# A graph network kernel: the edges' three fields in one table, the keys stored chunk by chunk

## The chip, the core and the metric

The kernel runs on one core of a Trainium2 chip. The time is the device time of one execution, in microseconds (us). The core has five engines with an instruction queue each: PE (TensorE, matrix products), DVE (VectorE), ACT (ScalarE), POOL (GpSimd) and SP (SyncE, which here only issues DMAs). They meet through semaphores. DMAs issued by one of them run on the core's 16 DMA engines.

## The reference

The inputs are 3125 nodes with 128 features and 100,000 edges (`src`, `dst`, `edge_weight`), sorted by `dst`. Two graph layers follow each other, each on the normalised and rectified rows:

```python
# layer 0, on h = relu(layernorm(x)); 8 heads of 16
h = layer_norm(feat, ln1_g, ln1_b)
fh, ft, fe = (h @ W.T for W in (W_head, W_tail, W_ent))
e = einsum('ehd,xhd->eh', leaky_relu(fh[src] * ft[dst], 0.2), attn)
e = e * log(in_degree)[dst] / 16
a = softmax of e over the edges of one dst
f = fe
for _ in range(5):
    f = 0.85 * segment_sum(f[src] * a, dst) + 0.15 * fe
rst = f + feat
x = x + (relu(layer_norm(rst, ln2_g, ln2_b) @ W_ff1.T + b_ff1) @ W_ff2.T + b_ff2 + rst)
# layer 1, on h = relu(layernorm(x)): three normalised convolutions with self loops
h = relu(conv(h, W0, b0)); h = relu(conv(h, W1, b1)); x = x + conv(h, W2, b2)
```

## The kernel before

**Items and groups.** The edges stand in 782 tiles of 128. The nodes are cut in 25 buckets of 125. An item is one tile together with one bucket, so that all its edges that count end in that bucket; there are 806, padded to 816. Four items are a group, four groups (slots k = 0 to 3) one turn of a loop, so a pass over all edges is 51 turns and 204 groups. Items are numbered turn by turn, but their order in the edge list is by 16 chunks of 51: item r x 16 + c is the r-th of chunk c.

**Start.** SP loads `dst` twice, copies `src`, `dst` and `edge_weight` to three DRAM tensors `sorted_src`, `sorted_dst`, `sorted_edge_weight` (782 rows of 128 words each), loads `x` and then the weights and biases (L504). DVE counts the buckets' bounds from `dst` and whether the edges are in order; if they weren't, a branch would sort them and write the three tensors anew. With these inputs the branch isn't taken. SP raises `edges_sorted` when it is past that branch, which stands behind its loads. PE transposes the weights (L925 to L929) and DVE copies them (L1335 to L1337). DVE then normalises `x`.

**Items' rows.** Once the tile of each item is known (`item_t`), POOL gathers the three fields of all items: KB = 7 times three indirect DMAs (L670), each of 128 rows of 512 B. DVE waits for all of them (`rows_in`) between the two parts of its second layernorm, at L1351, and makes local `dst`, `src` and the keys (L1351 to L1355). The keys (`dst` x 32 + bucket, one number an edge) go to DRAM (L529, `item_key_d`, one row of 128 an item). PE transposes the fields (L939).

**Score pass.** POOL gathers rows of 1024 B of `tab_he` for the four items of a group (L680), SP stores half of what came to `edge_fe` (L558), DVE multiplies, applies the slope and sums by head (L1395 to L1404) and builds one-hot rows (L1145), PE transposes these (L982), ACT copies the transposes (L783), PE multiplies them by the tails of the bucket (L989), and ACT stages the next indices for POOL (L746). That staging waits for the store of the group that had the slot before, and ACT takes its instructions in order, so the copy L783 of the next group stands behind that wait.

**What stands between the turns of the score pass.** After turn 14 (WIN_GATHER_AT) POOL gathers the fields again, for 11 x 128 items of windows of five nodes (L691, 33 indirect DMAs). DVE works on them before turn 22, PE and ACT turn them at turn 26, and SP stores them at turn 31 (L543, `cols_d`). At turn 33 (KEY_LOAD_AT) SP loads the keys, each chunk to eight partitions (one a head): 16 DMAs of 50 rows and 16 of the last row (L550, L553, `key` and `key_last`). They stand ahead of that turn's stores on SP. DVE uses the keys from turn 36 on.

**Then** come four scans for the softmax, five rounds of message passing over `edge_fe` and `tab_f`, the feed-forward part and the three convolutions.

Of the kernel before, what the change touches and what calls it, by code (L numbers as in the profile page):

```python
# [33 lines left out]
P = 128  # L34
N_NODES = 3125
N_EDGES = 100000
F = 128
# [76 lines left out]
def gnn_stack(nc, a, out):  # L114
    ctx = ExitStack()
    with ctx:
# [6 lines left out]
        def dram(name, shape, dt=F32):  # L123
# [117 lines left out]
        row_raw = [U[:, k * KB * P:(k + 1) * KB * P].rearrange("p (k e) -> p k e", e=P) for k in range(3)]  # L241
        row_i = [row_raw[0].bitcast(I32), row_raw[1].bitcast(I32), row_raw[2]]
# [26 lines left out]
        win_rows = [U[:, k * WIN_ITEMS:(k + 1) * WIN_ITEMS] for k in range(3)] + [raw[:]]  # L269
        win_tmp = [U[:, 3 * WIN_ITEMS + k * WINDOWS:3 * WIN_ITEMS + (k + 1) * WINDOWS] for k in range(3)]  # L270
        assert 3 * WIN_ITEMS + 3 * WINDOWS <= 2 * NB * F and 3 * F + 2 * D_FF <= WIN_ITEMS
# [211 lines left out]
        def _(sp):  # L483

            in_rows = {n: a[n][0:TILES * P].rearrange("(p t) -> p t", p=P) for n in srt}
# [22 lines left out]
            with sp.If(sp.value_load(disorder[0:1, 0:1], min_val=0, max_val=TILES * P) != 0):  # L508
# [7 lines left out]
                for n, v in (("src", s_raw.bitcast(I32)), ("dst", s_digit.bitcast(I32)), ("edge_weight", dst_allw)):  # L516
                    sp.dma_start(srt[n].rearrange("t e -> (t e)").rearrange("(p t) -> p t", p=P),
                                 v).then_inc(edges_copied, 16)
                sp.wait_ge(edges_copied, 16 * 6)
            sp.sem_inc(edges_sorted, 1)  # L520
# [8 lines left out]
            sp.dma_start(item_key_d.rearrange("(k p) e -> p k e", p=P), row_f[1]).then_inc(key_out, 16)  # L529
# [6 lines left out]
            for r0, r1 in cut(0, WIN_OUT_AT, KEY_LOAD_AT, FULL_ITERS, ITERS):  # L536
                if r0 == WIN_OUT_AT:

                    sp.wait_ge(win_known, 1)
                    sp.dma_start(win_d.rearrange("(k p) -> p k", p=P), win_f[:, 0, :],  # L540
                                 allow_slow_non_contiguous=True).then_inc(win_out, 16)
                    sp.wait_ge(win_cols, 4)
                    sp.dma_start(cols_d, U[:, 0:3 * WIN_ITEMS]).then_inc(win_out, 16)  # L543
                if r0 == KEY_LOAD_AT:

                    sp.wait_ge(key_out, 16)
                    sp.wait_ge(win_out, 32)
# [82 lines left out]
        def _(pool):  # L630
# [1014 lines left out]
```

## Time and profile before

| | us |
|---|---|
| median of three runs (lowest, highest) | 7711.03 (7701.76, 7712.64) |
| the profiled execution | 7684.18 |
| its span in the profile | 7682.0 |
| busy PE, DVE, POOL, ACT | 4338.9, 3895.8, 4129.5, 417.4 |
| score pass (gathers of tab_he begin at 158.06) | about 158 to 1573 |

Numbers in brackets behind an instruction are the time that its engine sat idle before it and what released it. "remote" and "another core or an unknown queue" stand for a release that the profile can't name. SPq and POOLq are the issuing queues.

### The profile page before, as it was taken

Reading aid. Unit: us, or ns where it says so; the run is one execution under the profiler, and the core shown is the slowest. Engines: PE = TensorE matmul, PEld = TensorE weight load, DVE = VectorE, ACT = ScalarE, POOL = GpSimd, SP = SyncE. Lnnn points to the kernel's source line nnn. Section 1 sums busy time; section 2 is a strip of 40 time slices with the busy share of each in tenths; the row PEclk is TensorE's granted clock in tenths of the full one; section 3 lists DMA queues with packets and bytes.
Section 4 is the critical chain, followed back from the end, with each engine's and each line's share of the span. In section 5 each row is a group of like instructions: output and inputs, shape, how many; then the busy total and the mean of one; then the engine's idle time right before and its main releaser. Section 6 shows DMA issues by size and latency. Waiting matters only on the chain.

```text
span 7682.0 us, 96654 instructions
## 1 busy us (share of the span) xinstructions
PE 4338.9 (56%) x19868; PEld 3743.1 (49%) x19869; DVE 3895.8 (51%) x8771; ACT 417.4 (5%) x1409; POOL 4129.5 (54%) x4109
## 2 busy tenths in 40 slices
PE   4544534516677777755555544555554555554799
PEld 1433434415566666744444433444443444443699
DVE  7554545677745555435555534555543555553411
ACT  0111101110000000000000000000000000000100
POOL 2566657611066666656666666666665666666000
PEclk9555555558955555555555555555555555555899
DMA  2333454405522222222222212222222222222376
GB/s 64 108 115 111 124 127 125 124 23 154 159 62 63 63 63 63 58 54 64 63 64 64 65 50 65 64 65 64 64 61 55 63 65 64 64 64 51 149 270 238
DMA packets 540070, 671.65 MB, mean 87 GB/s; under 512 B 102862, under 2 KB 425131, under 8 KB 529996
## 3 DMA queue, kind: packets, MB, share of 16 engines
q0 software_dynamic: 143584, 320.73, 15.8%
q1 hardware_dynamic: 393026, 345.94, 14.6%
q10 hardware_dynamic: 3418, 4.48, 0.2%
q8 instruction: 18, 0.29, 0.0%
q14 instruction: 24, 0.20, 0.0%
HBM read 511.17 MB, written 160.80 MB: 87 GB/s over the span
## 4 chain that ended last, share of the span: by engine, by line
another core or an unknown queue 28%; DVE 24%; PE 19%; issue 18%; DVEq 4%; DMA 3%; POOL 2%; SPq 1%; ACT 1%; ACTq 0%; POOLq 0%; PEldq 0%; PEld 0%
PE ps L1101 6%; DVE gap L1180 5%; DVE U L1205 4%; PE ps L876 4%; DVE U L1145 3%; PE ps L888 3%; DVE gap L1164 2%; PE ps L989 2%; DMA U<-edge_fe 2%; POOL U L680 2%; DVEq L1164 1%; DVE gap L1168 1%; DVEq L1180 1%; DVE gap L1160 1%
## 5 line engine op out<-in xcount | busy, mean ns | idle before, releaser
L680 POOL DMA_INDIRECT U<-tab_f,stage x3224 | 3197.0, 992 | 2100.9 <-issue 950.5
L888 PE MATMUL ps<-U 128*125 128x128 f32 x8160 | 2130.8, 418 | 458.7 <-DVE U L1205 233.3
L888 PEld LDWEIGHTS ps<-U 128*125 128x125 f32 x8160 | 1731.2, 300 | 667.7 <-issue 667.2
L876 PE MATMUL ps<-gap 128*128 128x125 f32 x2816 | 842.8, 453 | 1742.1 <-DVE gap L1168 1010.8
L876 PEld LDWEIGHTS ps<-gap 128*128 128x128 f32 x2816 | 657.5, 324 | 1927.7 <-DVE gap L1168 1097.6
L1180 DVE SCALAR_TENSOR_TENSOR gap<-gap,U,ps 128x125 f32<-128x125 f32 x1408 | 487.8, 346 | 1856.3 <-remote 1572.1
L680 POOL DMA_INDIRECT U<-tab_he,stage x806 | 839.5, 1042 | 597.9 <-ACT stage L746 283.0
L1145 DVE TENSOR_TENSOR U<-dloc,iota_p 128x500 f32<-128x500 f32 x1225 | 835.1, 682 | 577.7 <-DMA U<-tab_f,stage 517.6
L989 PE MATMUL ps<-U 125*128 x1632 | 421.6, 440 | 669.2 <-ACT U L783 409.9
L989 PEld LDWEIGHTS ps<-U 125*128 125x128 f32 x1632 | 362.6, 327 | 728.8 <-issue 728.8
L1205 DVE TENSOR_TENSOR U<-U,ex_it 128x512 f32<-128x512 f32 x1020 | 705.9, 692 | 0.0
L746 ACT COPY stage<-src_it 128x4 int32 (+1 forms) x1023 | 195.1, 194 | 5466.1 <-remote 2812.0
L885 PEld LDWEIGHTS ps<-w_it,U 128*125 128x125 f32 x1632 | 438.6, 329 | 99.5 <-issue 99.2
L1395 DVE TENSOR_TENSOR U<-U,ps 128x512 f32<-128x512 f32 x204 | 140.7, 690 | 585.8 <-remote 372.8
L885 PE MATMUL ps<-w_it,U 128*125 x1632 | 362.5, 291 | 64.2 <-DVE U L1145 34.3
L1158 DVE TENSOR_TENSOR gap<-U,iota_p 128x256 f32<-128x256 f32 x704 | 301.3, 428 | 162.8 <-DVE gap L1180 50.1
L1164 DVE TENSOR_SCALAR gap<-iota_p,U,raw 128x5 f32<-128x5 f32 x1408 | 336.4, 308 | 0.3 <-issue 0.2
L1168 DVE TENSOR_TENSOR gap<-gap 128x250 f32<-128x250 f32 x704 | 296.3, 421 | 24.5
L982 PE MATMUL ps<-ident,U 128*125 128x128 f32 x816 | 230.3, 437 | 47.5 <-DVE U L1145 47.5
L982 PEld LDWEIGHTS ps<-ident,U 128*125 128x125 f32 x816 | 191.7, 325 | 65.1 <-DVE U L1145 61.0
L1597 DVE TENSOR_TENSOR U<-ps,gap 128x125 f32<-128x125 f32 x75 | 21.7, 289 | 380.8 <-PE ps L1101 380.8
L1101 PE MATMUL ps<-ex_it,U 125*128 125x125 f32 x1500 | 171.5, 274 | 2.2 <-DVE ex_it L1591 2.2
(241 smaller groups left out, 2463.4 us busy)
## 6 DMA issues: line engine op xcount, KB each, us to landing
adj<-gap SPq DMA_DIRECT2D x1408, 64.0 KB
edge_fe<-U SPq DMA_DIRECT2D x204, 256.0 KB
U<-edge_fe SPq DMA_DIRECT2D x204, 256.0 KB, 3.0
U<-tab_f,stage POOLq DMA_INDIRECT x3224
ex_it<-adj SPq DMA_DIRECT2D x30, 1600.0 KB, 6.2
U<-adj SPq DMA_DIRECT2D x30, 1600.0 KB, 6.2
fe_a<-adj SPq DMA_DIRECT2D x15, 1600.0 KB, 6.2
U<-tab_he,stage POOLq DMA_INDIRECT x806
```

What stands on the lines that cost most here:

```text
L680: pool.indirect_dma_start(to[:, k, j, :], None, table, bass.IndirectOffsetOnAxis(ap=stage[:, k, j:j + 1], axis=0)).then_inc(got[k], 16)
L876: mm = nc.tensor.matmul(ps[:, 7 * BANK + j * CELL:7 * BANK + (j + 1) * CELL], hot_p[:, k % 2, j, :], prod[:, k % 2, j, :], start=True, sto ...
L885: nc.tensor.matmul(ps[0:BN, bass.ds(b + W_SUMS, 1)], hot[:, k, j, :], w_it[:, bass.ds(r * PER_ITER + (k * G + j), 1)], start=False, stop=F ...
L888: mm = nc.tensor.matmul(ps[0:BN, bass.ds(b * F, F)], hot[:, k, j, :], ga[:, k, j, :], start=False, stop=False, skip_group_check=True)
L982: t = nc.tensor.transpose(bank(k % 2)[0:BN, j * P:(j + 1) * P], hot[:, k, j, :], ident[:])
L989: mm = nc.tensor.matmul(bank(2 + k % 2)[:, j * F:(j + 1) * F], hot_t[:, k % 2, j, :], nb_pad[0:BN, bass.ds(b, 1), :].rearrange("p b f -> p ...
L1101: mm = nc.tensor.matmul(bank(u, BN).rearrange("p (w d) -> p w d", d=WN), rows_[0:BN, b, :], cells[:, :, b, :], start=(b == 0), stop=(b == ...
L1145: return v.tensor_tensor(to[:, (k + ahead) % SLOTS], dloc[:, bass.ds(item_of(r, k, ahead), G)].unsqueeze(2).to_broadcast([P, G, BN]), iota ...
L1164: v.tensor_scalar(hot_d[:, k % 2, j, :], iota_bn[:, 0:WN], win_dd[:, bass.ds(win_item(s, r, k, j), 1)], win_w[:, bass.ds(win_item(s, r, k, ...
L1168: v.tensor_tensor(prod[:, k % 2].rearrange("p j (b d) -> p j b d", d=WN), hot_bk[:, k % 2].unsqueeze(3).to_broadcast([P, BG, NB, WN]), hot ...
L1180: ins = v.scalar_tensor_tensor(out=win_acc[:, k, j, 0:CELL], in0=before, scalar=win_same[:, bass.ds(win_item(s, r, k, j), 1)], in1=ps[:, 7 ...
L1205: v.tensor_tensor(rows_, rows_, by, ALU.mult).then_inc(msgs_ready, 1)
```

## The change

The three fields are written to one table, `sorted`, of 782 rows with `src`, `dst` and `edge_weight` side by side (three DMAs, each writing 512 B of every row of 1536 B). The items' rows come by 7 gathers of 1536 B a row in place of 21 of 512 B, the windows' by 11 in place of 33. What reads the fields does so through views with a stride of 384 words. The keys are stored by chunk (eight DMAs), so that a chunk's 50 rows are one run of 25,600 B in DRAM, and are loaded by 16 DMAs of one run a partition and 16 short ones, alternating. The windows' columns now go to DRAM by three DMAs.

```diff
-        srt = {n: dram("sorted_" + n, (TILES, P), d)
-               for n, d in (("src", I32), ("dst", I32), ("edge_weight", F32))}
+        FIELDS = ("src", "dst", "edge_weight")
+        srt = dram("sorted", (TILES, len(FIELDS), P), I32)
+        plain = [dram("sorted_" + n, (TILES, P), I32) for n in FIELDS]
-        item_key_d = dram("item_key_d", (KB * P, P))
+        item_key_d = dram("item_key_d", (CHUNKS, KB * P // CHUNKS, P))
...
-        row_raw = [U[:, k * KB * P:(k + 1) * KB * P].rearrange("p (k e) -> p k e", e=P) for k in range(3)]
-        row_i = [row_raw[0].bitcast(I32), row_raw[1].bitcast(I32), row_raw[2]]
+        row_all = U[:, 0:3 * KB * P].bitcast(I32).rearrange("p (k n) -> p k n", k=KB)
+        row_i = [row_all[:, :, n * P:(n + 1) * P] for n in range(2)]
+        row_w = U[:, 0:3 * KB * P].rearrange("p (k n) -> p k n", k=KB)[:, :, 2 * P:3 * P]
...
-            for n in srt:
-                sp.dma_start(srt[n].rearrange("(a t) e -> a (t e)", a=2),
-                             a[n][0:TILES * P].rearrange("(a n) -> a n", a=2)).then_inc(edges_copied, 16)
+            for k, n in enumerate(FIELDS):
+                of = a[n] if n != "edge_weight" else a[n].bitcast(I32)
+                sp.dma_start(srt[:, k, :], of[0:TILES * P].rearrange("(t e) -> t e", e=P)).then_inc(edges_copied, 16)
...
-            sp.dma_start(item_key_d.rearrange("(k p) e -> p k e", p=P), row_f[1]).then_inc(key_out, 16)
+            steps = P // CHUNKS
+            for n in range(steps):
+                sp.dma_start(item_key_d.rearrange("c (k n) e -> n c k e", n=steps)[n],
+                             row_f[1][n * CHUNKS:(n + 1) * CHUNKS]).then_inc(key_out, 16)
...
-                    sp.dma_start(cols_d, U[:, 0:3 * WIN_ITEMS]).then_inc(win_out, 16)
+                    for n in range(3):
+                        sp.dma_start(cols_d[:, n * WIN_ITEMS:(n + 1) * WIN_ITEMS].rearrange("p (k e) -> p k e", e=P),
+                                     win_to[n]).then_inc(win_out, 16)
...
-                    chunks = item_key_d.rearrange("(r c) e -> c r e", c=CHUNKS)
                     for c in range(CHUNKS):
-                        sp.dma_start(key[c * HEADS:(c + 1) * HEADS, :].rearrange("p (r e) -> p r e", e=P),
-                                     chunks[c, 0:CI - 1].partition_broadcast(HEADS)).then_inc(key_in, 16)
-                    for c in range(CHUNKS):
+                        own = item_key_d[c].rearrange("r e -> (r e)")
+                        sp.dma_start(key[c * HEADS:(c + 1) * HEADS, :],
+                                     own[0:KEY_MAIN].partition_broadcast(HEADS)).then_inc(key_in, 16)
                         sp.dma_start(key_last[c * HEADS:(c + 1) * HEADS, :],
-                                     chunks[c, CI - 1].partition_broadcast(HEADS)).then_inc(key_in, 16)
+                                     own[KEY_MAIN:L].partition_broadcast(HEADS)).then_inc(key_in, 16)
...
+            tiles = srt.rearrange("t n e -> t (n e)")
             for k in range(KB):
-                for name, to in zip(("src", "dst", "edge_weight"), row_i):
-                    pool.indirect_dma_start(to[:, k, :], None, srt[name],
-                                            bass.IndirectOffsetOnAxis(ap=item_t[:, k:k + 1], axis=0)).then_inc(rows_in, 16)
+                pool.indirect_dma_start(row_all[:, k, :], None, tiles,
+                                        bass.IndirectOffsetOnAxis(ap=item_t[:, k:k + 1], axis=0)).then_inc(rows_in, 16)
...
             for k in range(KW):
-                for name, to in zip(("src", "dst", "edge_weight"), (win_rows[0], win_rows[2], win_rows[3])):
-                    to = to[:, k * P:(k + 1) * P]
-                    pool.indirect_dma_start(to if name == "edge_weight" else to.bitcast(I32), None, srt[name],
-                                            bass.IndirectOffsetOnAxis(ap=win_t[:, k:k + 1], axis=0)
-                                            ).then_inc(win_rows_in, 16)
+                pool.indirect_dma_start(win_all[:, k, :].bitcast(I32), None, tiles,
+                                        bass.IndirectOffsetOnAxis(ap=win_t[:, k:k + 1], axis=0)).then_inc(win_rows_in, 16)
```

The waits' counts follow (for instance `rows_in` for 7 DMAs, `win_out` for 4, `key_out` for 8). Three places of the order show it. On SP at the start, before the change, with the shape of each DMA behind its name (outer count first):

```order
L486 DMA U<-in_dst 128x782
L487 DMA U<-in_dst 128x782
L489 DMA sorted_src<-in_src 16x6256
L489 DMA sorted_dst<-in_dst 16x6256
L489 DMA sorted_edge_weight<-in_edge_weight 16x6256
L491 DMA h<-in_x 125x25x128
L504 DMA raw<-in_L_gnn_W_head 128x128
```

and after it:

```order
L492 DMA U<-in_dst 128x782
L493 DMA U<-in_dst 128x782
L496 DMA sorted<-in_src 782x128
L496 DMA sorted<-in_dst 782x128
L496 DMA sorted<-in_edge_weight 782x128
L497 DMA h<-in_x 125x25x128
L510 DMA raw<-in_L_gnn_W_head 128x128
```

The copies keep their place ahead of `x` and the weights, and have 782 rows of 128 words where they had 16 of 6256. On SP inside the score pass, from the end of turn 30 to turn 33, before the change:

```order
L540 DMA win_d<-win_f 128x11x1
L543 DMA cols_d<-U 128x4224
L555 UNCONDITIONAL_BRANCH
L555 ISA
L558 ISA
L558 DMA edge_fe<-U 128x4x128
...
L550 DMA U<-item_key_d 8x50x128 x16
L553 DMA key_last<-item_key_d 8x128 x16
```

and after it (the pair of L564 and L566 stands 16 times):

```order
L552 DMA win_d<-win_f 128x11x1
L556 DMA cols_d<-U 128x11x128
L556 DMA cols_d<-U 128x1408
L556 DMA cols_d<-U 128x11x128
...
L564 DMA U<-item_key_d 8x6400
L566 DMA key_last<-item_key_d 8x128
```

The store of the columns is three DMAs, and a load of the keys has one run a partition where it had 50. On POOL, the item gathers, then a turn of the score pass, before the change (the three L670 rows stand seven times):

```order
L670 DMA U<-sorted_src,item_t 128x128
L670 DMA U<-sorted_dst,item_t 128x128
L670 DMA U<-sorted_edge_weight,item_t 128x128
...
L674 UNCONDITIONAL_BRANCH
L674 ISA
L680 DMA U<-tab_he,stage 128x256 x4
```

and after it, with the window gathers behind the turns:

```order
L683 DMA U<-sorted,item_t 128x384 x7
L687 UNCONDITIONAL_BRANCH
L687 ISA
L693 DMA U<-tab_he,stage 128x256 x4
...
L702 DMA U<-sorted,win_t 128x384 x11
```

The gathers stand where they stood, with 384 words a row.

## Rows read from the trace of the kernel before

**Rows 1.** The page's costliest groups: busy us, mean ns | idle us before, releaser
```profile
L680 POOL DMA_INDIRECT U<-tab_he,stage x806 | 839.5, 1042 | 597.9 <-ACT stage L746 283.0
```
**Rows 2.** Busy time of L1395 by stretch: us, DVE busy (count), PEclk, DMA share, GB/s
```profile
543.00:647.00 104.00, 6.21 (x9) 0.50 0.32 93
647.00:1096.00 449.00, 48.96 (x71) 0.50 0.46 128
1096.00:1196.00 100.00, 6.20 (x9) 0.50 0.55 106
```
**Rows 3.** Timeline around the window gathers: start us, us, engine line
```profile
553.51 0.96 POOL L691 DMA_INDIRECT U<-sorted_src,win_t  x1 [0.30 <-issue]
...
564.37 0.69 DVE L1395 TENSOR_TENSOR U<-U,ps 128x512 f32<-128x512 f32 x1 [17.55 <-remote]
...
594.32 0.95 POOL L691 DMA_INDIRECT raw<-sorted_edge_weight,win_t  x1 [0.31 <-issue]
595.58 0.96 POOL L680 DMA_INDIRECT U<-tab_he,stage  x1 [0.30 <-issue]
...
597.27 0.69 DVE L1395 TENSOR_TENSOR U<-U,ps 128x512 f32<-128x512 f32 x1 [29.33 <-remote]
```
**Rows 4.** The chain that ended last, its long pieces: start us, us
```profile
546.79 28.76 another core or an unknown queue
576.25 31.50 another core or an unknown queue
...
1320.18 17.71 another core or an unknown queue
```
**Rows 5.** Timeline of SP's queue around the key loads, issues merged by line
```profile
1035.84 0.71 SPq L543 DMA_DIRECT2D cols_d<-U  x1
1049.56 36.54 SPq L558 DMA_DIRECT2D edge_fe<-U  x8
1086.36 51.51 SPq L550 DMA_DIRECT2D U<-item_key_d  x16
1137.92 8.05 SPq L553 DMA_DIRECT2D key_last<-item_key_d  x16
```
**Rows 6.** Waits from 1096 to 1196 us: waited for, us, times, longest
```profile
ACT stage L746 <- DMA edge_fe<-U: 48.2, 1, 48.2
DVE U L1395 <- PE ps L989: 40.5, 2, 40.3
```
**Rows 7.** Timeline of the start: start us, us, engine line
```profile
4.25 16.86 SPq L504 DMA_DIRECT2D raw<-in_L_gnn_W_head  x1
...
27.95 1.38 SPq L504 DMA_DIRECT2D b_gcn<-in_L_gnn_b  x3
...
35.95 1.06 PE L929 MATMUL ps<-ident,raw 128*128 128x128 f32 x4
...
41.69 1.21 POOL L670 DMA_INDIRECT U<-sorted_src,item_t  x1 [38.99 <-DVE item_t L1320]
...
42.72 0.56 DVE L1335 COPY w_qkv<-ps 128x384 f32<-128x384 f32 x1
...
83.40 0.96 POOL L670 DMA_INDIRECT U<-sorted_edge_weight,item_t  x1 [0.30 <-issue]
...
86.01 1.09 DVE L1351 TENSOR_TENSOR U<-U,item_f 128x896 f32<-128x896 int32 x1 [3.74 <-DMA U<-sorted_edge_weight,item_t]
```
**Rows 8.** DMA issues by line: KB each, median us from issue to landing
```profile
sorted_edge_weight<-in_edge_weight SPq DMA_DIRECT2D x1, 391.0 KB, 6.4
```
**Rows 9.** SP's DMA queue, 7124.2 to 7128.5 us: packets, MB, share of 16 engines
```profile
q1 hardware_dynamic: 160, 1.81, 99.1%
```
**Rows 10.** The same, 541 to 542 us, a store to edge_fe (128 rows)
```profile
q1 hardware_dynamic: 472, 0.24, 88.8%
```
**Rows 11.** The same, 130 to 139 us, a store to tab_he (125 rows)
```profile
q1 hardware_dynamic: 1915, 0.98, 35.9%
```
**Rows 12.** The same, 1127 to 1137 us, the key loads
```profile
q1 hardware_dynamic: 1300, 0.65, 61.7%
```

More of the change, by code:

```diff
@@ L266, in gnn_stack @@
         s_lower = sort_part(P)
-        win_rows = [U[:, k * WIN_ITEMS:(k + 1) * WIN_ITEMS] for k in range(3)] + [raw[:]]
+        win_all = U[:, 0:3 * WIN_ITEMS].rearrange("p (k n) -> p k n", k=KW)
+        win_src, win_dst, win_wt = (win_all[:, :, n * P:(n + 1) * P] for n in range(3))
+        win_bkt = U[:, 3 * WIN_ITEMS:4 * WIN_ITEMS].rearrange("p (k e) -> p k e", e=P)
+        win_rows = [win_src, win_bkt, win_dst, win_wt]
+        win_to = [win_src, win_bkt, win_dst, raw[:].rearrange("p (k e) -> p k e", e=P)]
         win_tmp = [U[:, 3 * WIN_ITEMS + k * WINDOWS:3 * WIN_ITEMS + (k + 1) * WINDOWS] for k in range(3)]
-        assert 3 * WIN_ITEMS + 3 * WINDOWS <= 2 * NB * F and 3 * F + 2 * D_FF <= WIN_ITEMS
+        assert 4 * WIN_ITEMS <= 2 * NB * F and 3 * WIN_ITEMS + 3 * WINDOWS <= 2 * NB * F and 3 * F + 2 * D_FF <= WIN_ITEMS
         cols_at = 2 * NB * F
@@ L483, in _ @@
         def _(sp):
-            in_rows = {n: a[n][0:TILES * P].rearrange("(p t) -> p t", p=P) for n in srt}
+            in_rows = {n: a[n][0:TILES * P].rearrange("(p t) -> p t", p=P) for n in FIELDS}
             sp.dma_start(dst_all, in_rows["dst"]).then_inc(dst_in, 16)
             sp.dma_start(dst_next, a["dst"][1:TILES * P + 1].rearrange("(p t) -> p t", p=P)).then_inc(dst_in, 16)
-            for n in srt:
-                sp.dma_start(srt[n].rearrange("(a t) e -> a (t e)", a=2),
-                             a[n][0:TILES * P].rearrange("(a n) -> a n", a=2)).then_inc(edges_copied, 16)
+            for k, n in enumerate(FIELDS):
+                of = a[n] if n != "edge_weight" else a[n].bitcast(I32)
+                sp.dma_start(srt[:, k, :], of[0:TILES * P].rearrange("(t e) -> t e", e=P)).then_inc(edges_copied, 16)
             sp.dma_start(h0[0:BN], nodes_of(a["x"])).then_inc(x_in, 16)
@@ L515, in _ @@
                 sp.wait_ge(sort_split, 1)
-                for n, v in (("src", s_raw.bitcast(I32)), ("dst", s_digit.bitcast(I32)), ("edge_weight", dst_allw)):
-                    sp.dma_start(srt[n].rearrange("t e -> (t e)").rearrange("(p t) -> p t", p=P),
-                                 v).then_inc(edges_copied, 16)
+                for k, v in enumerate((s_raw, s_digit, dst_allw)):
+                    sp.dma_start(plain[k].rearrange("t e -> (t e)").rearrange("(p t) -> p t", p=P),
+                                 v.bitcast(I32)).then_inc(edges_copied, 16)
                 sp.wait_ge(edges_copied, 16 * 6)
+                for k in range(len(FIELDS)):
+                    sp.dma_start(srt[:, k, :], plain[k]).then_inc(edges_copied, 16)
+                sp.wait_ge(edges_copied, 16 * 9)
             sp.sem_inc(edges_sorted, 1)
@@ L793, in _ @@
                 act.wait_ge(win_turned, n + 1)
-                nc.scalar.copy(win_rows[n], ps[:, 4 * BANK:4 * BANK + WIN_ITEMS]).then_inc(win_cols, 1)
+                nc.scalar.copy(win_to[n], ps[:, 4 * BANK:4 * BANK + WIN_ITEMS].rearrange("p (k e) -> p k e", e=P)
+                               ).then_inc(win_cols, 1)
             score_groups(WIN_TURN_AT, ITERS)
             act.wait_ge(key_free, 1)
-            act.wait_ge(win_out, 32)
+            act.wait_ge(win_out, 64)
             for n in range(-(-CI // BPB)):
@@ L819, in _ @@
             act.dma_start(x_sb[0:BN], nodes_of(a["x"])).then_inc(x_again, 16)
-            act.wait_ge(win_out, 32)
+            act.wait_ge(win_out, 64)
             act.dma_start(wrow, win_d.partition_broadcast(P)).then_inc(wrow_in, 16)
@@ L934, in _ @@
             pe.wait_ge(rows_ready, 2)
-            for v, rows_ in enumerate((row_f[2], row_raw[2], row_f[0])):
+            for v, rows_ in enumerate((row_f[2], row_w, row_f[0])):
                 if v == 2:
@@ L1367, in _ @@
             dve.wait_ge(items_ready, 2)
-            dve.wait_ge(key_out, 16)
+            dve.wait_ge(key_out, 16 * (P // CHUNKS))
             dve.sem_inc(table_ready, 1)
@@ L1437, in _ @@
             score_groups(WIN_COUNT_AT, WIN_ROWS_AT)
-            dve.wait_ge(win_rows_in, 16 * 3 * KW)
+            dve.wait_ge(win_rows_in, 16 * KW)
             w_src, w_bkt, w_dst = win_rows[0:3]
```

10 lines of the change are left out of this document (5 added, 5 removed).

## The prediction

> **What bounds the kernel now.** I read the page first, then the spans of one instruction per group of edges, then the waits, the timeline of three places, and last the DMA rows of short windows. The change touches the first 1580 us of the 7682 us span only: the start, and the score pass, whose gathers of tab_he run from 158 to 1566 us. The five rounds of message passing, the softmax scans and the convolutions keep their instructions and their DMAs.
>
> The score pass works on 204 groups of four items. Each group is gathered by GpSimd (four DMA_INDIRECT of about 1.04 us and 0.3 us between them [rows 1]), used by PE, ScalarE and VectorE, and stored by SyncE, and its slot is given out again when the store has landed. VectorE's first multiplication (L1395) counts the groups. It runs 71 times in the 449 us from 647 to 1096 us, 6.3 us a group, but only 9 times in the 104 us from 543 to 647 us and 9 times in the 100 us from 1096 to 1196 us [rows 2]. At 6.3 us these nine groups would be 57 us, so 47 us are lost in the first stretch and 43 us in the second. These are the two places that the change aims at.
>
> The first loss is the block of 33 window gathers, which stands in GpSimd's order ahead of group 56. It begins at 553.51 and the next gather of tab_he starts at 595.58 us: 42.1 us, 1.27 us each [rows 3]. VectorE has idle times of 17.55 and 29.33 us in it [rows 3], and the chain's two longest pieces of unnamed waiting of the whole run, 28.76 and 31.50 us from 546.79 and 576.25, reach into it; the next longest is 17.71 us [rows 4].
>
> The second loss is the load of the keys. SyncE spends 51.51 us on 16 loads of 400 pieces of 512 B and 8.05 us on the 16 short ones [rows 5]. The stores of the groups stand behind them on SyncE: ScalarE waits 48.2 us for one store, and VectorE 40.3 us for what follows from it [rows 6].
>
> At the start, VectorE reaches the edges' fields 3.74 us before the last of the 21 gathers has landed [rows 7].
>
> **The change part by part.**
>
> *Item gathers, 21 to 7.* They run from 41.7 us to 84.4 us, and VectorE waits 3.74 us for the last [rows 7]. Seven take a third of that, about 14 us, so that VectorE's layernorm ends later than they do. Gain 3.7 us, and the next thing is VectorE itself, which then goes on without a gap.
>
> *Window gathers, 33 to 11.* Rows of 512 and of 1024 B take GpSimd the same 0.95 us at the least ([rows 3], both lines), so I take the same for 1536 B. 22 gathers less are 22 x 1.27 = 28 us. Bounds: where the unnamed holdups of PE and ScalarE in this stretch had another cause, the block was partly covered, and as little as 8 us comes back; where the whole loss goes with the block it is 47 us. I take 28 us, since both long pieces of unnamed waiting fall on the block and nothing like them elsewhere.
>
> *Key loads.* After the change a load is 8 pieces of 25.6 KB and a short one 8 pieces of 512 B, 3.3 MB in all as before. On SyncE 32 issues at 0.3 to 0.4 us (the short ones take 8.05 / 16 = 0.5 at the most [rows 5]) are 10 to 16 us. The data: pieces of 12.5 KB move 1.81 MB in 4.3 us, 420 GB/s with 99% of 16 engines busy [rows 9]; 3.3 MB need 8 us at that rate and 16 us if only eight engines take part. The store of the next group then lands some 12 to 24 us after 1086 us, where today it is issued only at 1146 us. VectorE idles 40.3 us of these 60 today, so it had work for the first 20 or so: nearly all of its idle time goes, and up to 43 us of the stretch. Against that, gathers share engines with large pieces for 16 us: up to 7 us. I take 36 us, bounds 25 and 43.
> In sentences of its own: the Trainium skill (DMA: Bandwidth & Descriptors, Why a DMA increments its semaphore by 16 and not by 1) says that a DMA runs on the largest number of engines up to 16 that divides the slowest dimensions of both sides, which is 8 here. Its figure of about 27 GiB/s for an engine (same page, Specifications) would make this an estimate of 14 to 15 us for the data, inside my 8 to 16.
>
> *Key store, 1 DMA to 8.* It is issued once L1355 has run, some 2 us behind L1351 [rows 7], and waited for only ahead of the tab_he stores; eight issues at the 0.5 us of a short one [rows 5] are 4 us, and VectorE and PE have work until 126 us. Nothing.
>
> *Store of the window columns, 1 DMA to 3.* 128 pieces of 16.9 KB become 2816 pieces of 512 B and 128 of 5.6 KB. Today SyncE issues it at 1035.84 and the next store only at 1049.56 us [rows 5]. Stores of 128 rows move 472 pieces of 512 B in 1 us [rows 10], so 2816 take 6 us; at the pace of a key piece (76 ns on its engine, below) over 16 engines it is 13 us, with the rest 16. Against the 13.7 us of today that is -5 to +4. I take 0.
>
> *Strided views* on VectorE, PE and ScalarE: the inner run stays 128 words and the counts stay, so nothing.
>
> *The three copies into the one table.* Here the change speaks against itself. Before, each copy was 16 pieces of 25 KB, and one landed 6.4 us after its issue [rows 8]. Now each is 782 pieces of 512 B, 2346 in all, and they stand ahead of the load of x and of every weight load on SyncE, which today is held for 16.86 us by the load of x [rows 7]. Engine time of a piece: the 125-row DMA in 130 to 139 us moves 1915 pieces with 35.9% of 16 engines, 0.359 x 16 x 9 us / 1915 = 27 ns; the 128-row store 0.888 x 16 x 1 us / 472 = 30 ns; the key loads 0.617 x 16 x 10 us / 1300 = 76 ns [rows 10 to 12]. Engines at work: 125 rows keep 5.7 engines' time busy, 128 rows 14.2. That fits a number of engines that divides the row count (125 = 5 x 25, 128 = 8 x 16). 782 is 2 x 17 x 23, which leaves two. Then the copies take 2346 / 2 x 27 ns = 32 us, where I put them at 5 today (the 6.4 us to the landing [rows 8] less the way to the engines, an estimate). So x and the weights come 27 us later. The path has cover: PE ends the weights' transposes at 37.0 us and VectorE copies them at 42.72 us [rows 7], so about 6 us are free. SyncE signals the sorted edges after its last load (b_gcn, issued until 29.3 us today [rows 7]), so near 57 us, and seven gathers from there end near 72 us, long before the 103 us at which VectorE asks for them. Cost 27 - 6 = 21 us. Bounds: with 5.7 engines as for 125 rows it is 11 us for the copies and nothing on the path; with two engines at 76 ns it is 89 us and 78 on the path. I take the 27 ns of the 125-row rows, since they too are one DMA of many 512 B pieces on few engines.
> The page of the Trainium skill named above states that rule on the number of engines, and by it 782 rows run on two; the 125-row DMAs here agree with it (35.9% of 16 engines busy, near 5). By the rule the sum is the one below; by the packet rate of the 125-row DMA alone (1915 pieces in 9 us, 2346 in 11) it would be -68, which is rival A.
>
> Sum against the profiled execution, 7684.18 us (span 7682.0 and 2.2 around it): -3.7 - 28 - 36 + 0 + 21 = -47, so 7637 us. The median of the three runs, 7711.03, is 27 us above that execution; the time I predict stands on the median: 7711 - 47 = 7664 us.
>
> **The rivals.**
>
> A. The copies cost nothing. For it: if they spread as the 125-row DMAs do, 11 us of copies stand under the cover of 6. Against: 782 has no divisor like 5 or 16. Then 7711 - 68 = 7643.
>
> B. The holdups of PE and ScalarE between 543 and 647 us stay, because they are not the gathers' doing. For it: unnamed waits of 10 to 17 us are spread over the whole pass, and VectorE got nothing to do at 564 us though the gathers before the block had been issued by 553 us [rows 3]. Against: rows 4. Then only 8 or so of the 28 us come: 7684.
>
> C. Slower. The copies run on one engine, or on two at the slow pace of the key loads, and hold x, the weights and the sorted flag. The place is SyncE's queue before 21 us; it decides from the point where the copies take 79 us (5 + 6 + 68), which is 34 ns a piece on one engine or 67 ns on two. On one engine at 50 ns, between 27 and 76, they take 117 us: 112 - 6 - 68 = +38, so 7749. For it: DRAM to DRAM in pieces of 512 B is not in the trace, and the 76 ns are DRAM reads. Against: pieces to and from DRAM in the 125-row DMAs go at 27 ns, and the key loads read rows 8 KB apart, eight engines the same row.
>
> D. The large key pieces hold the gathers instead. 25.6 KB on an engine that also serves gathers of 4 KB pieces; if the store of the next group and the gathers wait for all of it, half the key gain goes: 7682. Against: large pieces of the window columns cost their stretch little (pace 6.3 around them).
>
> **How the numbers follow.** The forecast has 0.52 (its own range 7640 to 7690), A 0.17, B 0.13, D 0.10, C 0.08. The range that should hold 8 in 10 leaves out C and the lower tail, where the gather block gives back all 47 us and the copies are free (7624): 7632 to 7702. 0.2% is 15 us, about what a measurement of this kernel can tell from no change. The forecast, A, B and D are below 7695.6 but for their upper tails: faster 0.87. Same, 0.06, from those tails and the near part of C; slower 0.07 from C.
>
> **What would show it.** Copies: the load of W_head held for about 44 us on SyncE in place of 16.86, PE's first transposes near 61 us, the L1335 copy on VectorE near 63 us and the wait before L1351 gone. Window gathers: 11 of about 0.96 us, L1395 nine times in some 76 us there. Keys: the 32 loads issued within 16 us, no idle time above 15 us before L1395, the wait of ScalarE for edge_fe under 10 us. If W_head is held under 25 us, A is right; over 90 us, C. If VectorE still idles 25 us at a time around the 11 gathers, B is. The prediction is wrong if the stages after 1573 us change by more than 10 us in length, since nothing in them is touched.

## The result, and the profile after

The changed kernel is faster, by less than forecast.

| | before | after |
|---|---|---|
| median of the comparison, 17 runs each, us | 7704.59 | 7689.65 |
| ratio of after to before, 95% interval | | 0.9976 [0.9967, 0.9984] |
| the profiled execution's span, us | 7682.0 | 7693.0 |

0.9976 of 7705 us is 18.5 us less (12 to 25), where 47 were forecast; 7689.65 lies inside the range of 7632 to 7702 but 26 us above the predicted 7664. The ratio goes by the fast runs and leaves out one slow run of after (7831.33 us); the medians themselves differ by 14.9 us. A second comparison, further down, gave 0.9975 [0.9964, 0.9985]. The two profiled executions differ the other way, 7682.0 and 7693.0 us. Up to the first gather of the last group the profiled after is 2.8 us ahead (1558.8 against 1561.6); the 13.7 us that it loses from there to the end arise in stages whose instructions are the same in both. So the profiles are read by stretches, and the total by the repeated times.

**The start.** Timeline of the start of after: start us, us, engine line, in brackets the idle time and what ended it. It answers to [rows 7].

```profile
1.75 0.82 SPq L496 DMA_DIRECT2D sorted<-in_src  x1
2.62 8.72 SPq L496 DMA_DIRECT2D sorted<-in_dst  x1
11.38 9.16 SPq L496 DMA_DIRECT2D sorted<-in_edge_weight  x1
20.59 9.16 SPq L497 DMA_DIRECT2D h<-in_x  x1
29.80 16.05 SPq L510 DMA_DIRECT2D raw<-in_L_gnn_W_head  x1
...
52.68 1.38 SPq L510 DMA_DIRECT2D b_gcn<-in_L_gnn_b  x3
...
55.48 1.14 POOL L683 DMA_INDIRECT U<-sorted,item_t  x1 [52.79 <-SPq L529]
...
56.88 0.90 PE L936 MATMUL ps<-ident,raw 128*128 128x128 f32 x3 [23.94 <-DMA b_gcn<-in_L_gnn_b]
...
59.60 0.56 DVE L1346 COPY w_qkv<-ps 128x384 f32<-128x384 f32 x1 [13.45 <-PE ps L940]
...
98.88 1.08 DVE L1362 TENSOR_TENSOR U<-U,item_f 128x896 f32<-128x896 int32 x1
```

SP is held 8.72, 9.16 and 9.16 us, each time behind one more copy, and W_head is through at 45.85 instead of 21.11 us. The last weight is issued at 54.06 instead of 29.33. PE waits for it and starts the transposes at 56.88, VectorE's copy stands at 59.60 instead of 42.72. L1362 (L1351 before) has no wait in front of it any more, but is 12.9 us later. The first score gather starts at 170.3 instead of 158.1 us. SP's DMA queue from 5 to 30 us (packets, MB, share of 16 engines), a stretch in which only the three copies run:

```profile
q1 hardware_dynamic: 2126, 1.09, 14.3%
```

So 2.3 pieces of 512 B are under way on average (0.143 x 16), each takes 27 ns (0.143 x 16 x 25 us / 2126), and one starts every 11.8 ns. The 2346 pieces of the three copies need 27.6 us.

**The window block.** Timeline of after around the window gathers, which answers to [rows 3]:

```profile
579.10 1.11 POOL L693 DMA_INDIRECT U<-tab_he,stage  x1 [0.30 <-issue]
580.51 0.95 POOL L702 DMA_INDIRECT U<-sorted,win_t  x1 [0.31 <-issue]
...
588.65 0.69 DVE L1406 TENSOR_TENSOR U<-U,ps 128x512 f32<-128x512 f32 x1 [9.27 <-remote]
...
593.34 0.96 POOL L702 DMA_INDIRECT U<-sorted,win_t  x1 [0.30 <-issue]
594.61 0.96 POOL L693 DMA_INDIRECT U<-tab_he,stage  x1 [0.30 <-issue]
...
613.97 0.69 DVE L1406 TENSOR_TENSOR U<-U,ps 128x512 f32<-128x512 f32 x1 [21.75 <-remote]
```

Eleven gathers of 0.96 us fill 14.1 us where 33 filled 42.1. A row of 1536 B costs GpSimd what one of 512 B does. VectorE's idle times of 17.55 and 29.33 us are now 9.27 and 21.75. In the chain that ended last, the pieces of unnamed waiting answer to [rows 4] (28.76 and 31.50 us):

```profile
579.38 9.24 another core or an unknown queue
592.21 21.73 another core or an unknown queue
```

L1406 (L1395 before) by stretch: us, DVE busy (count), PEclk, DMA share, GB/s. It answers to [rows 2]:

```profile
531.00:613.00 82.00, 6.21 (x9) 0.50 0.46 137
613.00:1080.00 467.00, 51.70 (x75) 0.50 0.45 126
1080.00:1180.00 100.00, 6.20 (x9) 0.50 0.55 115
```

Nine groups take 82 us where they took 104, the middle keeps its pace (6.2 us a group), and the last stretch, the one with the key loads, is as long as it was: 9 in 100 us.

**The key loads.** SP's queue in after, issues merged by line, which answers to [rows 5]:

```profile
1037.96 4.88 SPq L556 DMA_DIRECT2D cols_d<-U  x3
1052.43 32.06 SPq L571 DMA_DIRECT2D edge_fe<-U  x8
1086.95 0.69 SPq L564 DMA_DIRECT2D U<-item_key_d  x1
1088.35 0.69 SPq L566 DMA_DIRECT2D key_last<-item_key_d  x1
...
1102.15 0.30 SPq L566 DMA_DIRECT2D key_last<-item_key_d  x1
1103.16 62.98 SPq L571 DMA_DIRECT2D edge_fe<-U  x7
```

Waits of after from 1090 to 1150 us (us in total, times, longest), which answer to [rows 6]:

```profile
ACT stage L756 <- DMA edge_fe<-U: 41.0, 1, 41.0
DVE U L1406 <- PE ps L1000: 38.9, 2, 38.1
```

SP is free of the 32 loads after 15.5 us instead of 59.6, as forecast. Nothing came of it: ScalarE still waits 41.0 us for a store to edge_fe (48.2 before) and VectorE 38.1 us at a time (40.3 before). The DMA rows of after from 1086 to 1145 us (packets, MB, share of 16 engines) show why; they answer to [rows 12]:

```profile
DMA packets 2989, 6.18 MB, mean 105 GB/s; under 512 B 559, under 2 KB 2381, under 8 KB 2861
q1 hardware_dynamic: 2269, 4.21, 43.9%
```

The 128 packets that are not under 8 KB are the 25.6 KB pieces. The first starts at 1086.5 and the last ends at 1144.3 us: 57.8 us for 3.3 MB, no faster than SP's 59.6 us before. One piece takes 2.62 us (median), and 5.8 of them are on their way on average. The wait has moved from SP's queue into the DMA queues. The store that ScalarE waits for stands behind the pieces there: it is issued at 1103.16 us or later, and ScalarE goes on at 1145.68, 1.4 us behind the end of the last piece:

```profile
1145.68 0.19 ACT L756 COPY stage<-src_it 128x4 int32 x1 [40.99 <-DMA edge_fe<-U]
```

In the six other profiles with eight pieces at a time and this wait (after again, keys alone, windows undone, copies even, sources, spread) it ends 1.3 to 1.6 us behind the last piece, wherever that falls.

### The profile page after: what moved, and what is told of

The parts are those of the page before. It is cut to its first block, busy times and chain, and to the rows that moved or that the text cites. A ratio compares the mean times of both kernels' runs of the same rounds, so it can differ in the third digit from the quotient of the medians.

```text
span 7693.0 us, 96627 instructions
## 1 busy us (share of the span) xinstructions
PE 4341.4 (56%) x19868; PEld 3744.9 (49%) x19869; DVE 3898.3 (51%) x8771; ACT 418.1 (5%) x1409; POOL 4067.2 (53%) x4073
## 3 DMA queue, kind: packets, MB, share of 16 engines
q1 hardware_dynamic: 391970, 345.94, 14.5%
## 4 chain that ended last, share of the span: by engine, by line
another core or an unknown queue 28%; DVE 24%; issue 19%; PE 18%; DVEq 4%; DMA 4%; SPq 1%; POOL 1%; ACT 1%; ACTq 0%; POOLq 0%; PEldq 0%; PEld 0%
PE ps L1112 5%; DVE gap L1191 5%; DVE U L1216 5%; PE ps L887 4%; DVE U L1156 3%; DVE gap L1175 2%; PE ps L899 2%; PE ps L1000 2%; DMA U<-edge_fe 2%; DVEq L1175 1%; POOL U L693 1%; DVE gap L1179 1%; DVEq L1191 1%; DVE gap L1171 1%
## 5 line engine op out<-in xcount | busy, mean ns | idle before, releaser
L1406 DVE TENSOR_TENSOR U<-U,ps 128x512 f32<-128x512 f32 x204 | 140.6, 689 | 568.4 <-remote 385.2
```

## The experiments

All times are ratios to the kernel before, measured beside it on one chip. The positions come from the profiles: "first gather of group g" is the start of GpSimd's first gather for it. Of an experiment that ran only once (keys_spread, keys_sources, keys_wide, keys_by_four, before again) the profile alone is used. The diffs show each edit in short.

**Two controls.** Kernel before and kernel after once more.

> The kernel before once more, for one look: how far two profiles of one kernel differ. If the holdups of the score groups have fixed places, the gathers of each group stand within 3 us of those in the first profile; if they fall at random, the difference moves by 5 to 15 us along the groups, as it does between before and after in the stretches that the change does not touch.

> The changed kernel once more, beside the three others of this call. If its ratio to the kernel before holds, 0.997 to 0.998. It also shows how far two profiles of it differ: in the first one the groups drift from 12 us late (group 0) to 23 us late (group 48) against the kernel before; if that is chance, here they stay within 5 us of 13.

| first gather of group, us | 0 | 48 | 54 | 60 | 132 | 138 | 200 |
|---|---|---|---|---|---|---|---|
| before | 158.1 | 508.7 | 543.5 | 626.2 | 1087.7 | 1165.2 | 1556.0 |
| before, again | 158.0 | 506.2 | 542.3 | 622.0 | 1082.8 | 1154.9 | 1549.4 |
| after | 170.3 | 531.5 | 569.6 | 623.4 | 1082.4 | 1159.1 | 1553.3 |
| after, again | 170.7 | 523.1 | 559.7 | 613.7 | 1076.9 | 1142.0 | 1542.0 |

The second comparison of after gave 7684.00 us against 7702.88, ratio 0.9975. Both outcomes of the first expectation show: the first 130 groups stay within 5 us, the stretch behind moves by up to 10. In the first profile of after groups 0 to 48 take 10.6 us more than in the first of before; in the second 1.8, so that drift was chance: keys_alone, which has the copies and gathers of before, takes 358.9 us there, where before takes 350.6 and after 361.2. The distance from group 132 to 138 differs by 5.5 us between the profiles of before and by 11.5 between those of after. From the first gather of the last group to the end, unchanged work, the two profiles of before differ by 13.3 us (6120.4 and 6107.1). Only a place measured in several profiles can be read to a few us.

**Copies spread evenly.** Each field goes in two DMAs, 768 rows cut in 16 and 14 left over.

```diff
-sp.dma_start(srt[:, k, :], of[0:TILES * P].rearrange("(t e) -> t e", e=P))
+sp.dma_start(srt[0:EVEN, k, :].rearrange("(a t) e -> a t e", a=16),      # EVEN = 768
+             of[0:EVEN * P].rearrange("(a t e) -> a t e", a=16, e=P))
+sp.dma_start(srt[EVEN:TILES, k, :], of[EVEN * P:TILES * P].rearrange("(t e) -> t e", e=P))
```

> The changed kernel, but each field is copied into the table by two DMAs: 768 of the 782 rows split evenly over 16 ways (48 rows each), and the 14 rows left over. Theory (the start is 12 us late because each copy of 782 rows runs on two ways only, 391 pieces of 512 B one after the other, and W_head stands in line behind them): W_head issues near 25 us instead of 45.85, the first transposes and the first score gather come 12 us or more earlier, the latter near 158 us, and the time falls by 10 to 14 us against the changed kernel, to 7676 to 7680 us. Rival (the copies are not what holds the start; the number of pieces is, whatever they are spread over, since there are 6 more DMAs' worth of pieces in all): W_head stays near 46 us, the time within 3 us of the changed kernel. Rival 2 (the start is mended, but later holdups take it back): gather of group 0 earlier by 12 us, time unchanged.

SP's queue, and VectorE at the edges' fields:

```profile
1.75 0.66 SPq L497 DMA_DIRECT2D sorted<-in_src  x1
2.45 0.89 SPq L499 DMA_DIRECT2D sorted<-in_src  x1
...
8.55 13.99 SPq L514 DMA_DIRECT2D raw<-in_L_gnn_W_head  x1
...
34.47 0.90 PE L940 MATMUL ps<-ident,raw 128*128 128x128 f32 x3 [1.43 <-issue]
...
82.03 1.08 DVE L1366 TENSOR_TENSOR U<-U,item_f 128x896 f32<-128x896 int32 x1
```

7652.30 us, ratio 0.9954 [0.9937, 0.9970], against 0.9976 for after: 17 us (some 3 to 31 by the two intervals), the centre above the 10 to 14 expected. The number of pieces is the same, 2346, only how they are shared out is not, so the first rival is out. W_head is through at 22.54, the transposes start at 34.47, and the first score gather at 154.0 us. The three profiles with even copies (the two of "Both mended" too) have it at 153.9 on average: 17.4 us ahead of the mean of eight profiles with the copies as changed (171.3), and 3.9 ahead of before (157.8, three profiles). These 3.9 us are the 7 item gathers in place of 21: L1366 starts at 82.03 with nothing in front of it, where before it stood at 86.01 after a wait of 3.74 [rows 7]. The copies had hidden that gain. The second rival is out too: group 200 is at 1538.8, earlier than in either profile of after.

**Windows undone.** 33 gathers of 512 B again, from three tables copied behind the weights.

```diff
-indirect gather win_all[:, k, :] <- sorted[win_t]
+for n in range(3): indirect gather win_all[:, k, n * P:(n + 1) * P] <- plain[n][win_t]
```

> The changed kernel, but the window rows come by 33 gathers of 512 B again, from three tables that are copied behind the loads of the weights (three more copies of 400 KB at the start, in the shape of the kernel before). Theory (22 gathers less are worth 28 to 37 us on POOL's queue): 7718 to 7727 us where the changed kernel takes 7690, that is a ratio of 1.002 to 1.003, and the groups from 60 on stand 28 to 37 us later than in the changed kernel. Rival (a gather's cost goes by its bytes, or the gain belongs to the random holdups): 7690 to 7700, groups from 60 on less than 10 us later.

```profile
573.73 0.96 POOL L708 DMA_INDIRECT U<-sorted_src,win_t  x1 [0.30 <-issue]
...
614.73 0.96 POOL L708 DMA_INDIRECT U<-sorted_edge_weight,win_t  x1 [0.30 <-issue]
615.99 0.96 POOL L698 DMA_INDIRECT U<-tab_he,stage  x1 [0.30 <-issue]
```

7701.52 us, ratio 1.0023 [1.0011, 1.0035]: 36 us above after, of which about 2 are the three further copies (first gather at 173.1). From group 54 to group 60 it takes 80.5 us. The four profiles with 33 gathers show 79.7 to 84.8, mean 81.9; the eleven with 11 show 51.1 to 54.3, mean 53.1. The window gathers are worth 28.8 us. Their bytes are the same in both, so the rival falls. One sign of the expectation was missed: group 60 stands only 17 and 27 us behind the two profiles of after, not 28 to 37. The first of them was itself 10 us late at group 54 (569.6, against 559.8 here and 559.7 in the second).

**Keys undone, and the key part alone.** The old store and loads in the changed kernel; the new ones in the kernel before.

```diff
 keys_undone, on the kernel after (keys_alone is the reverse, on the kernel before)
-for n in range(8): store of item_key_d as "c (k n) e -> n c k e"[n]
-key[c * 8:(c + 1) * 8, :] <- item_key_d[c], 6400 keys, to 8 partitions
+one store of item_key_d as "(k p) e -> p k e"
+key[c * 8:(c + 1) * 8, :] <- chunks[c, 0:50] as "p (r e) -> p r e", to 8 partitions
```

> The changed kernel with the key store and the key loads as before; the one table, its copies and its 7 and 11 gathers stay. Theory (the long runs did not speed the key loads up: the 32 loads still hold the next score groups for about 55 us): within 8 us of the changed kernel, so 7690 to 7698 us where the kernel before takes 7705 and the changed one 7690, a ratio of 0.998 to 0.999. Rival (the key loads did give their 36 us, and something else took it back): 7720 to 7726 us, a ratio of 1.002 to 1.003. The copy of the hot rows of group 134 then stands about 41 us behind that of group 133 by the theory, by the rival later than in the changed kernel by 30 us or more.

> The kernel before with the key part of the change alone: the key table chunk by chunk, stored by 8 DMAs, and the 32 loads of one run per partition; fields, copies and gathers as before. Theory (32 loads of 8 neighbouring partitions are bound at their destination, so that their shape is worth next to nothing): within 4 us of the kernel before, ratio 0.9995 to 1.0005, the groups around the loads (132 to 138) as far apart as before, 65 to 78 us. Rival (the part is worth the 11 us by which the changed kernel and the one with the keys undone differ): ratio 0.998 to 0.999. The forecast's own value for this part, 36 us, would be 0.995.

Keys undone: 7681.38 us against 7686.75, ratio 0.9990 [0.9981, 0.9999]. Keys alone: 7694.59 against 7703.25, ratio 0.9984 [0.9972, 0.9997]. The first is 11 us above after's ratio (some 1 to 20 by the two intervals), the second 12 us below before (2 to 22). So the key part is worth something, about 11 us by the times, and the 36 us are excluded by both. Keys undone came out as its theory had it (0.998 to 0.999). With keys alone the theory (within 4 us) missed, and the ratio is the one that its rival named. From group 132 to 138, with the old loads 77.5, 72.0 and 70.0 us (before twice, keys undone), mean 73.2; with the new ones to neighbouring partitions 76.6, 65.1, 69.5, 77.5 and 70.5 (after twice, copies even, windows undone, keys alone), mean 71.8. ScalarE's long wait for a store there says the same: 48.2, 34.6 and 35.2 us with the old loads, 41.0, 29.6, 34.0, 44.5 and 36.0 with the new ones. The profiles find 1.4 us, less than two profiles of one kernel differ by, and where the other ten would be I can't show.

**Where the loads are bound.** Five edits of the long loads alone; the short ones go along. The first three keep the number of loads.

```diff
 keys_spread    key[c::16, :]                <- chunk c, to 8 partitions
 keys_by_four   key[32 * (c // 4) + c % 4 : ... : 4, :] <- chunk c, to 8 partitions
 keys_sources   key[c * 8:(c + 1) * 8, :]    <- 8 different chunks
 keys_wide      key[n * 16:(n + 1) * 16, :]  <- all 16 chunks, n = 0..7
 keys_by_head   key[h::8, :]                 <- all 16 chunks, h = 0..7
```

> The changed kernel, but its key loads go by head: 8 loads of 6400 keys and 8 of 128, each writing 16 partitions that lie 8 apart, from 16 different rows of the key table; the same bytes in the same long pieces. Theory P (what bounds the loads is that each writes only 8 neighbouring partitions): the 3.3 MB go through in 10 to 20 us instead of 55, the issues of SP behind them are no longer held, and the time falls by 20 to 40 us against the changed kernel, to 7650 to 7670 us. Rival E (it is only the number of DMA engines at work, 8 of 16): 27 us instead of 55, 7665 to 7675. Rival C (the score gathers that run at the same time hold them, or SP's issuing): no change, 7685 to 7695. The rival that 8 engines reading one row hold each other can give the same as P here; the next two runs tell these apart.

> The changed kernel with its 32 key loads and their sources unchanged, but each writes 8 partitions that lie 16 apart instead of 8 neighbours (so the keys stand in the wrong partitions; the work behind them does not depend on their values). Theory P: a long load takes about half of its 3.4 us or less, the 32 are through in 15 to 30 us. Rival S (8 engines reading the same row of the key table) and rival E (8 engines at work): as in the changed kernel, SP held until about 55 us after the first issue, long loads issued 2.5 us apart.

> The changed kernel with its 32 key loads to the same 8 neighbouring partitions each, but reading 8 different rows of the key table instead of one row 8 times (so most partitions hold other keys; the work behind them does not depend on their values). Rival S: the loads are through in 15 to 30 us. Theory P and rival E: as in the changed kernel, SP held until about 55 us after the first issue.

> The changed kernel, but 8 long loads, each to 16 neighbouring partitions from the 16 rows of the key table (so the keys stand in the wrong partitions; the work behind does not depend on their values). It differs from the loads by head, whose long pieces were through in 22 us, in the destinations alone, and from the changed kernel's (58 us) mostly in that 16 pieces are on their way at a time and not 8. Theory P (which partitions are written together is what counts): 29 us or more for the long pieces. Rival E (only the number of pieces on their way): 22 us. If both count: between 22 and 29.

> The changed kernel with its 32 loads and their sources, but each writes 8 partitions that lie 4 apart (so the keys stand in the wrong partitions; the work behind does not depend on their values). With neighbours the long pieces took 58 us, with 16 apart 40 us. If what counts is how far apart the partitions lie, 4 apart lies between, 45 to 55 us. The Trainium skill (page SBUF - State Buffer, section on the DMA port swizzle) groups partitions by fours to a port; by that rule 8 partitions 4 apart reach twice as many ports as 8 that are 16 apart, so 40 us or less, if not bound by the engines then 30.

DMA rows of each kernel, over the stretch from the first long piece to the end of the last. In each, the packets less those under 8 KB are the 128 long pieces. Keys_sources, 1091 to 1147 us:

```profile
DMA packets 3214, 6.30 MB, mean 112 GB/s; under 512 B 555, under 2 KB 2606, under 8 KB 3086
```

Keys_spread, 1086 to 1126 us:

```profile
DMA packets 2733, 6.02 MB, mean 151 GB/s; under 512 B 546, under 2 KB 2133, under 8 KB 2605
```

Keys_wide, 1090 to 1125 us:

```profile
DMA packets 1080, 4.85 MB, mean 139 GB/s; under 512 B 426, under 2 KB 589, under 8 KB 952
q1 hardware_dynamic: 542, 3.36, 70.9%
```

Keys_by_four, 1090 to 1119 us:

```profile
DMA packets 1679, 5.39 MB, mean 186 GB/s; under 512 B 489, under 2 KB 1115, under 8 KB 1551
q1 hardware_dynamic: 1019, 3.60, 38.9%
```

Keys_by_head, 1080 to 1103 us:

```profile
DMA packets 1211, 4.79 MB, mean 208 GB/s; under 512 B 421, under 2 KB 757, under 8 KB 1083
q1 hardware_dynamic: 730, 3.45, 70.5%
```

| | partitions of a load | long pieces through in | one piece, median | on their way | group 132 to 138 |
|---|---|---|---|---|---|
| after (twice) | 8 neighbours | 57.8, 45.3 | 2.62, 1.95 | 5.8, 6.0 | 76.6, 65.1 |
| sources | 8 neighbours | 55.1 | 2.25 | 5.5 | 73.4 |
| spread | 8, 16 apart | 39.6 | 1.83 | 5.9 | 58.3 |
| by four | 8, 4 apart | 27.8 | 1.21 | 5.8 | 48.4 |
| wide | 16 neighbours | 33.9 | 3.00 | 11.1 | 55.7 |
| by head | 16, 8 apart | 22.1 | 1.94 | 10.9 | 43.0 |

(us; "on their way" is the sum of the pieces' times over the stretch.) Different source rows to the same partitions change nothing: rival S is out. The same loads vary by themselves: in keys alone, copies even and windows undone they are through in 51.5, 49.9 and 62.7 us, at 2.15, 2.21 and 2.63 us a piece, and sources lies within that. With the sources and the number of pieces on their way kept, other destinations bring these 45 to 63 us down to 40 and to 28, in one profile each. Theory P is right in kind, but the 40 us of spread miss its 15 to 30. The number of pieces matters as well: by head is quicker than by four though each of its pieces takes longer. But with 16 to neighbours (wide) a piece takes 3.00 us, with 16 that lie 8 apart 1.94, so it is not the number alone, and rival E alone is out. Nor is it distance: 4 apart beats 16 apart, where distance would have given 45 to 55 us.

The Trainium skill (SBUF — State Buffer, Door 1: The DMA port swizzle) says that four neighbouring partitions share one of 16 ports, that those 32 further on use the same port and those 64 further on another, and that bandwidth goes by the number of ports reached. By its rule the pieces of one load stand four to a port for after, sources and wide, two for spread and by head, one for by four. The traces agree in the order: 1.95 to 3.00 us, 1.83 and 1.94, and 1.21 us a piece. The first two classes touch (after again and by head), so the map gives the order and not the whole size.

Loads by head are also worth their time: 7643.97 us against 7686.75, ratio 0.9945 [0.9931, 0.9958], 24 us below after. Waits of keys_by_head from 1080 to 1140 us:

```profile
DVE U L1404 <- remote: 17.2, 2, 8.9
...
DVE U L1404 <- PE ps L998: 9.2, 4, 5.5
...
ACT stage L754 <- DMA edge_fe<-U: 8.7, 2, 8.4
```

The wait of 41 us for a store is 8.4 (20.2 in spread, 20.3 in wide, 37.2 in sources, and none in by four), and six groups take 43.0 us, where the pace of 6.2 makes 37.

**Both mended.** Even copies with the loads by head; and with one load for all 128 partitions.

```diff
+own = item_key_d as "c r e -> c (r e)", each chunk 8 times
+key (128 partitions) <- own[:, :, 0:6400]
```

> The changed kernel with both edits, the even copies and the key loads by head. If both theories hold, their gains add: 10 to 14 us from the copies and 20 to 40 us from the loads, 7640 to 7660 us, a ratio of 0.992 to 0.994. If the loads' gain is hidden (the score gathers are then bound by PE or the accumulation), 7665 to 7680 us.

> The changed kernel with the even copies, and with the keys brought by one load that writes all 128 partitions (16 chunks by 8 heads) and one for the last 128 keys of each. Theory (destinations spread, 16 engines): as with the loads by head or better, the long pieces through in 15 to 22 us, 7605 to 7625 us, ratio 0.990 to 0.993. Rival (SP or the queue cuts such a load differently, or 16 engines writing 8 neighbours each are slow again): long pieces 40 us or more, 7640 to 7660 us, ratio 0.995 to 0.997.

By head: 7614.27 us against 7685.02, ratio 0.9914 [0.9895, 0.9932], 66 us below before and 48 below after. The two edits' own gains, 17 and 24 us, add up within the intervals. One load: 7634.59 against 7702.88, ratio 0.9913 [0.9898, 0.9929], the same. Its DMA row from 1066 to 1083 us:

```profile
DMA packets 303, 3.66 MB, mean 215 GB/s; under 512 B 46, under 2 KB 87, under 8 KB 175
q1 hardware_dynamic: 184, 3.30, 90.4%
```

The pieces are through in 16.8 us, and groups 132 to 138 take 34.0 us, no more than their pace, so the loads hold them no longer. The 7.5 us by which that stretch is shorter than with the loads by head (41.5) are not seen in the time. Both beat before and after.

## Why the prediction was right or wrong

- **Window gathers, 28 us: right.** 28.8 us between groups 54 and 60. Rival B (the holdups have another cause, 8 us) is wrong in size: they shrink with the block, though two of 9.27 and 21.75 us stay and their releaser is not named.
- **Item gathers, 3.7 us: right**, but only seen with the copies mended, 3.9 us. The seven take 8.7 us where I had 14: the 42.7 us of the 21 hold eight gathers of 2 to 4.9 us, which a third of the total carried along. I counted it beside the copies' cost; the sum is the same.
- **Copies, 21 us: right in mechanism, 3.6 too high.** They cost 17.4 us. A piece takes 27 ns, as I took it, but 2.3 are under way where I counted two, so the copies last 27.6 us and not 32. The last weight comes 24.7 us later where I had 27, and 7.3 of that are covered where I had 6. The rule of the Trainium skill (DMA: Bandwidth & Descriptors, Why a DMA increments its semaphore by 16 and not by 1) that the prediction weighed, that the number of engines divides the rows, holds here. By it 782 rows run on two engines and 125 on five, and the traces have 2.3 and 5.7 pieces under way; cut into 16, the same bytes cost next to nothing (W_head is through at 22.54 us, before at 21.11). Rivals A (free) and C (slower) are both out.
- **Key loads, 36 us: wrong, and this is the step that failed.** The forecast had SP's part right (15.5 us of issues for 10 to 16), and then said "3.3 MB need 8 us at that rate and 16 us if only eight engines take part". That rate, 420 GB/s, was read off transfers of another shape [rows 9]. Eight neighbouring destinations let the data through in 45 to 63 us. So the store did not land 12 to 24 us after 1086 us: of my signs for this part, no idle time above 15 us and a wait under 10 us, the run showed 38.1 and 41.0. The stretch in question shrank by 1.4 us, and by the times the part is worth about 11 us, below my lower bound of 25. I had also read SyncE's 59.6 us as the cost of 400 pieces of 512 B, when the same 3.3 MB to the same partitions take that long in long pieces. The estimate from the Trainium skill's figure for one engine (DMA: Bandwidth & Descriptors, Specifications), 14 to 15 us, fails for the same reason. Rival D expected half the gain to stay, for another cause (large pieces in front of the gathers); the loads by head have the same large pieces and bring the gain, so its mechanism is not it.
- **Key store and columns, nothing:** the store's 8 issues take 5.21 us at 101.98 and nobody waits for them; the three issues of the columns take 4.88 us and the next store goes out at 1052.43, 14.5 us after the first of them, where it was 13.7 before. Right.
- **The sum.** 17.4 - 3.9 - 28.8 - 1.4 = -16.7 us by the profiles, -26 with 11 us for the keys. Measured: -18.5 (-12 to -25). The gain of 47 was 28.5 us too large. The keys' term was 25 (by the times) to 35 us (by the profiles) too large; the copies, 3.6 too dear, take back some of it, and what is left is within the interval. The time is off by 26 us and not by 28.5, which is luck: before took 7704.59 beside after, 6.4 us less than the 7711.03 that the forecast stood on, and after's median lies 3.5 us above what the ratio gives.
- **A test that was too sharp.** "Wrong if the stages after 1573 us change by more than 10 us": they did by 13.7 in the first pair, but two profiles of before differ by 13.3 there.

## What to carry to other kernels

A rate belongs to a shape: before a transfer is priced with the bytes per microsecond of another one, compare how many pieces are on their way at once and which partitions they write together. Cutting the issue cost of a load helps only if the data behind it is quicker; look for the landing that the next store needs, not for the end of the issues. And cut a copy of rows so that its outer count is 16, as here: the same bytes with an outer count of 782 held the whole start.

## What the runs showed of the hardware

- A long piece into SBUF takes 1.21 us (21 GB/s) when the eight pieces of a load write partitions 4 apart, 1.83 us at 16 apart, and 3.00 us when sixteen write 16 neighbours. The order is not that of pieces per group of four neighbours, which is one for 4 apart and for 16 apart alike; it is that of the port map above, where 32 apart counts as the same. In the one load for all 128 partitions, with 14.5 pieces on their way, a piece takes 1.91 us, as by head; which partitions it writes at one time the trace does not tell.
- DRAM to DRAM, a copy of 782 rows of 512 B takes 9.2 us: 27 ns a piece, with 2.3 under way and one starting every 11.8 ns.
- A GpSimd gather of 128 rows takes 0.96 us and 0.30 us to the next whether a row has 512, 1024 or 1536 B. Some take longer: up to 4.9 us among the 21 of before at the start, up to 4.1 us among those of tab_he in after.
- Unnamed holdups of 6 to 30 us in the score pass are neither at fixed places nor explained. The same kernel's groups drift by up to 10 us from one profile to the next (569.6 and 559.7 at group 54 of after), and none of these runs tells what releases them.
